# Sample-major pair buffers, filled from a second set of transposes

## What was changed

The pair buffers become sample-major: all the elements of one matmul lie next to each other in a partition, where before they were 32 elements apart. Both now have 32 columns for each sample, so a product has 128 columns and not 104, and the order of the fields is all the even ones (padded to 16), then all the odd ones. The events O, which were nothing on TensorE, become a second set of transposes of z, written into a side bank sample-major; ScalarE copies the high part from that bank and makes the half of it for pair_v, VectorE makes the low part and copies the high one. Those who read gram or the buffer z wait accordingly.

```diff
-    USES = [e for e in ORDER if e[0] not in "OR"]
+    USES = [e for e in ORDER if e[0] != "R"]
...
-        pair_u = sb("pair_u", [P, SIDES, QUAD, APART], f32r)
-        pair_v = sb("pair_v", [P, FIELDS, P], f32r)
+        pair_u = sb("pair_u", [P, APART, SIDES, QUAD], f32r)
+        pair_v = sb("pair_v", [P, APART, SIDES, QUAD], f32r)
...
+        def spot(pairs, k, par, q):
+            first, n = BATCHES[q]
+            at = QUAD // 2 * par + first
+            return pairs[k:k + K, :, :, at:at + n].rearrange("p m s f -> p s m f")
+
+        def turned_pairs(t, q, par):
+            n = BATCHES[q][1]
+            return bank(("O", t, q))[K * par:K * (par + 1), 0:n * P].rearrange(
+                "p (s m f) -> p s m f", s=SIDES, f=n)
+
+        def wanted(t, q, s):
+            of = bank(("G", t, q))[QUAD * s:QUAD * (s + 1), :].rearrange("p (m c) -> p m c", c=P)
+            of = of[:, :, QUAD * s:QUAD * (s + 1)].rearrange("p m (r k) -> p m r k", r=2)
+            rows, at = placed(q, s)
+            return gram[rows, at, :].rearrange("p m (k r) -> p m r k", r=2), of[:, :, :, 0:FP]
...
     # GpSimd, before a gather into z
-                        pool.wait_ge(transposed, count("TX", ("T", t - 2, q)))
+                        pool.wait_ge(pairs_turned, len(BATCHES) * (t - 2) + q + 1)
...
     # TensorE, bank_free
+                    elif kind == "O":
+                        pe.wait_ge(pairs_act, len(BATCHES) * t + q + 1)
+                        pe.wait_ge(pairs_dve, len(BATCHES) * t + q + 1)
...
+            def transpose_pairs(t, q):
+                first, n = BATCHES[q]
+                bank_free(("O", t, q))
+                turned_out = bank(("O", t, q))[:, 0:n * P].rearrange("p (b k) -> p k b", k=n)
+                for j in range(n):
+                    last = nc.tensor.transpose(turned_out[:, j, :],
+                                               z[:, t % 2, P * (first + j):P * (first + j + 1)], ident[:])
+                last.then_inc(pairs_turned, 1)
...
-                wide = SIDES * FIELDS
                 for g in range(GB):
-                    b = GB * q + g
                     last = nc.tensor.matmul(
-                        bank(("G", t, q))[0:SIDES * QUAD, wide * g:wide * (g + 1)],
-                        pair_u[:, :, :, b].rearrange("p s f -> p (s f)"),
-                        pair_v[:, :, b:P:APART].rearrange("p f s -> p s f"), start=True, stop=True)
+                        bank(("G", t, q))[:, P * g:P * (g + 1)],
+                        pair_u[:, GB * q + g, :, :].rearrange("p s f -> p (s f)"),
+                        pair_v[:, GB * q + g, :, :].rearrange("p s f -> p (s f)"), start=True, stop=True)
...
     # ScalarE, pair_operands
-                act.wait_ge(x_hi_done, count("TX", ("T", t, q)))
+                act.wait_ge(pairs_turned, len(BATCHES) * t + q + 1)
                 for par in range(2):
-                    f = slice(2 * first + par, 2 * (first + n), 2)
-                    high = x_hi[K * par:K * (par + 1), t % XS, first:first + n, :].bitcast(fp32)
-                    nc.scalar.mul(pair_v[0:K, f, :], high, 0.5)
-                    last = nc.scalar.copy(pair_u[0:K, :, f, :].rearrange("p s f b -> p f s b"),
-                                          high.rearrange("p f (s b) -> p f s b", s=SIDES))
-                last.then_inc(pairs_act, 1)
+                    high = nc.scalar.copy(spot(pair_u, 0, par, q), turned_pairs(t, q, par))
+                high.then_inc(pairs_hi, 1)
+                act.wait_ge(pairs_hi, len(BATCHES) * t + q + 1)
+                for par in range(2):
+                    half = nc.scalar.mul(spot(pair_v, 0, par, q), spot(pair_u, 0, par, q).bitcast(fp32), 0.5)
+                half.then_inc(pairs_act, 1)
...
     # VectorE, pair_operands
-                dve.wait_ge(x_lo_done, count("TX", ("T", t, q)))
+                dve.wait_ge(pairs_hi, len(BATCHES) * t + q + 1)
                 for par in range(2):
-                    f = slice(2 * first + par, 2 * (first + n), 2)
-                    part = slice(K * par, K * (par + 1))
-                    low = x_lo[part, t % XS, first:first + n, :]
-                    nc.vector.tensor_copy(pair_u[K:2 * K, :, f, :].rearrange("p s f b -> p f s b"),
-                                          low.rearrange("p f (s b) -> p f s b", s=SIDES))
-                    last = nc.vector.tensor_copy(pair_v[K:2 * K, f, :],
-                                                 x_hi[part, t % XS, first:first + n, :])
+                    nc.vector.tensor_tensor(spot(pair_u, K, par, q), turned_pairs(t, q, par),
+                                            spot(pair_u, 0, par, q), ALU.subtract)
+                    last = nc.vector.tensor_copy(spot(pair_v, K, par, q), spot(pair_u, 0, par, q))
                 last.then_inc(pairs_dve, 1)
...
     # both, read_pairs
-                        last = nc.scalar.copy(
-                            gram[rows, at, :],
-                            of.rearrange("p (m j) -> p m j", m=GB)[:, :, FIELDS * s:FIELDS * (s + 1)])
+                        to, of = wanted(t, q, s)
+                        last = nc.scalar.copy(to, of)
...
     # VectorE, make_tail
-                nc.vector.transpose(square[:], gram[:].rearrange("p m j -> p j m")).then_inc(turned, 1)
+                nc.vector.transpose(square[:].rearrange("p j (k r) -> p j r k", r=2),
+                                    gram[:].rearrange("p (r m) j -> p j r m", r=2)).then_inc(turned, 1)
```

More of the change, by code:

```diff
@@ L176, in product_interaction_mlp_kernel @@
         x_lo_done = sem("x_lo_done")
+        pairs_hi = sem("pairs_hi")
         pairs_act = sem("pairs_act")
+        pairs_turned = sem("pairs_turned")
         pairs_dve = sem("pairs_dve")
@@ L373, in _ @@
             PARTS = {"T": transpose_z, "G": pair_products, "R": lambda t, q: None,
-                     "X": lambda t, _: transpose_tail(t), "O": lambda t, q: None, "W": keep_warm}
+                     "X": lambda t, _: transpose_tail(t), "O": transpose_pairs, "W": keep_warm}
             pe.wait_ge(ident_done, 1)
@@ L422, in read_pairs @@
                     for s in range(SIDES):
-                        of = bank(("G", t, q))[QUAD * s:QUAD * (s + 1), 0:SIDES * FIELDS * GB]
-                        rows, at = placed(q, s)
-                        last = nc.scalar.copy(
-                            gram[rows, at, :],
-                            of.rearrange("p (m j) -> p m j", m=GB)[:, :, FIELDS * s:FIELDS * (s + 1)])
+                        to, of = wanted(t, q, s)
+                        last = nc.scalar.copy(to, of)
                     last.then_inc(gram_act, 1)
@@ L467, in _ @@
             nc.vector.memset(w2b[:, 1, 0:2], 0.0).then_inc(w2_zero, 1)
-            nc.vector.memset(pair_u[:, :, FIELDS:QUAD, :].bitcast(fp32), 0.0).then_inc(pad_zero, 1)
+            for pairs in (pair_u, pair_v):
+                pads = pairs[:].bitcast(fp32).rearrange("p m s (r k) -> p (m s) r k", r=2)
+                last = nc.vector.memset(pads[:, :, :, FP:], 0.0)
+            last.then_inc(pad_zero, 1)
             def split_piece(m):
@@ L506, in read_pairs @@
                     for s in range(SIDES):
[L507 to L511, removed]
+                        to, of = wanted(t, q, s)
+                        last = nc.vector.tensor_copy(to, of)
                     last.then_inc(gram_dve, 1)
```

## What the kernel has to compute

```python
# B = 1024 samples, 26 fields, K = 64; HID = 325 + 26*64 + 13 = 2002
sparse_embed = emb_tables[field_idx[None, :], x_sparse]      # B x 26 x 64
z = sparse_embed.reshape(B, 26 * 64)
gram = jnp.einsum('bik,bjk->bij', sparse_embed, sparse_embed)
inner = gram[:, iu, ju]                                      # 325 pairs i < j
dnn_in = jnp.concatenate([x_dense, z, inner], axis=-1)
h = relu(dnn_in @ w1 + b1)                                   # w1: 2002 x 2002
out = sigmoid(h @ w2 + b2)
```

## Where the time went without the edit

| what | us |
| --- | --- |
| median of three runs | 491.07 |
| the profiled execution, its own time | 491.97 |
| its span in the profile | 490.2 |
| TensorE busy (matmuls) | 462.7 |
| VectorE busy | 324.7 |
| ScalarE busy | 250.6 |
| GpSimd busy | 243.5 |
| pair products on TensorE (256) | 66.6 |
| transposes of z on TensorE (104) | 16.9 |

### One profiled run, no edit

How to read it: one execution, slowest core, us unless ns; L and a number is a source line. 1 busy time by engine, 2 the same in 40 slices (tenths; PEclk the granted TensorE clock), 3 DMA queues, 4 the chain that set the end, 5 groups by cost and what they waited for, 6 DMA issues and landing times.

```text
span 490.2 us, 6190 instructions
## 1 busy us (share of the span) xinstructions
PE 462.7 (94%) x2113; PEld 395.7 (81%) x2113; DVE 324.7 (66%) x724; ACT 250.6 (51%) x438; POOL 243.5 (50%) x215
## 2 busy tenths in 40 slices
PE   8668988989999999999999999999999999999996
PEld 8557867967898889888878888889788878888884
DVE  3477697686666984798577677876876684446422
ACT  2457657446452865385537553764386443433311
POOL 5777787777778887888888878200000000000000
PEclk9899589798989999999999999999999999999998
DMA  6978557645756665477546755562546347556400
GB/s 157 252 244 228 124 153 193 170 109 110 192 118 184 196 187 160 114 181 217 149 112 175 233 142 149 160 216 84 162 148 179 96 157 245 165 163 212 150 3 0
DMA packets 28751, 78.29 MB, mean 160 GB/s; under 512 B 7696, under 2 KB 7704, under 8 KB 28720
## 3 DMA queue, kind: packets, MB, share of 16 engines
q1 hardware_dynamic: 22064, 71.07, 46.4%
q0 software_dynamic: 6656, 6.83, 11.2%
HBM read 77.87 MB, written 0.00 MB: 159 GB/s over the span
## 4 chain that ended last, share of the span: by engine, by line
PE 71%; POOL 16%; issue 6%; DVE 5%; DMA 1%; ACT 0%; ACTq 0%
PE acc L361 20%; PE acc L362 20%; PE acc L345 20%; POOL z L267 16%; PE side L312 9%; PE side L297 2%; DVE tail L524 1%; DVE square L520 1%; DVE gram L509 1%; DMA z<-in_L_rec_emb_tables_dram,idx 1%; DVE weighed L552 1%; PE side L322 1%; DMA idx<-in_r_x_sparse_dram 1%; ACT L449 0%; DVE w_lo L474 0%
## 5 line engine op out<-in xcount | busy, mean ns | idle before, releaser
L267 POOL DMA_INDIRECT z<-in_L_rec_emb_tables_dram,idx x208 | 242.5, 1166 | 66.3 <-issue 63.1
L361 PE MATMUL acc<-w_hi,x_hi 128*128 128x502 f32 (+3 forms) x512 | 208.5, 407 | 1.4 <-ACT x_hi L401 1.3
L362 PE MATMUL acc<-w_lo,x_hi 128*128 128x502 f32 (+3 forms) x512 | 203.3, 397 | 0.0
L474 DVE TENSOR_TENSOR w_lo<-w_raw,w_hi 128x1002 fp32r<-128x1002 f32 (+1 forms) x139 | 164.1, 1201 | 44.8 <-ACT w_hi L396 43.7
L396 ACT CAST w_hi<-w_raw 128x1002 fp32r<-128x1002 f32 (+1 forms) x139 | 140.2, 1031 | 52.5 <-PE acc L345 47.1
L345 PE MATMUL acc<-w_hi,x_lo 128*128 128x502 f32 (+3 forms) x512 | 144.6, 393 | 0.0
L361 PEld LDWEIGHTS acc<-w_hi,x_hi 128*128 128x128 f32 (+1 forms) x512 | 99.4, 194 | 21.1 <-issue 1.9
L345 PEld LDWEIGHTS acc<-w_hi,x_lo 128*128 128x128 f32 (+1 forms) x512 | 98.1, 192 | 20.2
L362 PEld LDWEIGHTS acc<-w_lo,x_hi 128*128 128x128 f32 (+1 forms) x512 | 99.0, 193 | 18.3
L312 PEld LDWEIGHTS side<-pair_v,pair_u 128*128 128x128 f32 x256 | 67.5, 347 | 2.7 <-issue 1.7
L312 PE MATMUL side<-pair_v,pair_u 128*128 128x104 f32 x256 | 66.6, 439 | 1.4 <-DVE pair_v L497 1.4
(11 more groups left out here) (33 smaller groups left out, 110.8 us busy)
## 6 DMA issues: line engine op xcount, KB each, us to landing
w_raw<-in_L_rec_w_dram SPq DMA_DIRECT2D x131, 501.0 KB, 4.2
z<-in_L_rec_emb_tables_dram,idx POOLq DMA_INDIRECT x208, 3.8
w_raw<-in_L_rec_w_dram SPq DMA_DIRECT2D x8, 270.1 KB
w2b<-in_L_rec_w_dram SPq DMA_DIRECT2D x1, 501.0 KB, 7.0
w2b<-in_L_rec_w_dram SPq DMA_DIRECT2D x1, 500.0 KB, 8.5
w_raw<-in_L_rec_w_dram SPq DMA_DIRECT2D x8, 50.9 KB
w_raw<-in_L_rec_b_dram SPq DMA_DIRECT2D x8, 3.9 KB
idx<-in_r_x_sparse_dram SPq DMA_DIRECT2D x1, 104.0 KB, 2.5
```

The source lines that it names most:

```text
L267: pool.indirect_dma_start(out=z[:, t % 2, K * f:K * (f + 1)], out_offset=None, in_=emb_rows, in_offset=bass.IndirectOffsetOnAxis(ap=idx[:, ...
L361: nc.tensor.matmul(o, hi, wh, start=k == 0, stop=False)
L362: nc.tensor.matmul(o, hi, wl, start=False, stop=False)
L474: nc.vector.tensor_tensor(w_lo[0:rows, slot, :], w_raw[0:rows, m % RAW, :], w_hi[0:rows, slot, :], ALU.subtract).then_inc(w_lo_done, 1)
```

## Timing with the edit

The edit saved 0.63% of the run time.

The change made the kernel faster by 0.6%: the ratio to the kernel before is 0.9937, with a 95% interval of 0.9911 to 0.9963. The medians of 29 runs each are 491.37 us (485.81 to 494.04) and 492.60 us; they are over all runs, the ratio over the undisturbed ones. The profiled execution took 488.85 us, its span is 487.0 us; the one of the kernel before took 491.97 us. Single executions differ by more than the change gains, so what follows compares stretches within these two traces.

What follows compares the result with a forecast made beforehand. The prediction took TensorE to bound the kernel from about 115 us on, the gathers of z before that. Six tiles give 15 us, late operands lose 3: 491 - 15 + 3 = 479 us, 80% between 469 and 489.

Steps and rivals of the forecast that it cites:

- gaps between operand elements made the product slow: Pair products on TensorE: 128-byte gaps blamed for 0.236 us each; contiguous 0.11 us expected, removing 4.0 us a tile.
- the second transposes cost 1.5 us a tile: On TensorE: 13 added transposes of 0.11 us, 1.4 us, plus about 0.1 us of hand-over a tile; net gain 2.5 us.
- tiles 0 and 1 give nothing: Start of the kernel: savings there come ahead of tile 2's gathers, which still land near 110 us; nothing counted.
- operands which start behind the second transposes can be late by up to 1 us: ScalarE and VectorE start operands one turn, about 2.7 us, before the first product; six tiles lose perhaps 3 us.
- The strongest way to the other side: Products stay slow (fixed float32 cost below some width), transposes and late operands only add: 501 us; slower by over 0.5%: 0.08.

## Afterwards

### Why the prediction was right in direction and wrong in size

The forecast was 479 us, 469 to 489, from 491; measured were 491.4 against 492.6, a gain of 0.6% where 2.4% was forecast. In the two traces the gain is 3.2 us, all of it behind turn 30 (126.7 us), where the forecast's sum has 12.

- That gaps between operand elements made the product slow, and that a gapless one takes 0.11 us: right. It went from 0.236 to 0.105 us, 4.2 us a tile. A kernel with only the stationary operand made gapless had 0.11 us a product with a gapped moving operand, so the stationary operand is the one that counts; the mean of the products' weight loads fell from 347 to 209 ns, and to 198 ns in that kernel. The Trainium skill gives the time of a weight load by its number of columns alone (TensorE: Matmul & The Clock Gate, "LDWEIGHTS (loading the stationary operand)": "it's the 128 columns that matter"); here the number was 128 in both kernels and the load took 347 and 209 ns, so the measurement decides against that rule. Its page SBUF — State Buffer, under "Door 1: The DMA port swizzle", says that accesses which each go to another 16-byte line pay a penalty; the elements were 128 bytes apart, and the stationary operand agrees with it, while the moving one showed 0.11 us (104 columns) against 0.105 us (128 columns, no gaps), hardly any penalty.
- That the second transposes cost 1.5 us a tile: right. The turns that hold them grew by 1.37 to 1.43 us a tile, the same within 0.04 us whether or not anyone read what they wrote. But tile 2's lie before turn 30, so five tiles paid, 7 us, where the sum has 9.
- That tiles 0 and 1 give nothing, since the gathers set the pace there: right. At turn 30 both traces stand at 126.7 us. (In the traces of five other kernels it was 126.7 to 131.5 us, so that start varies by more than the change gained.)
- That operands which start behind the second transposes can be late by up to 1 us, 3 us in all: this is the step that failed. For the first products it was right in kind and too small: the first product turn of a tile took 4.6 us against 3.7, with TensorE idle for 0.6 to 0.7 us in each of six tiles, and the product turns lost 4.6 us in all. Its four operations of about 0.4 us took 0.44 to 0.69 us on average. And it left out what else waits in the same lists. ScalarE and VectorE take their work in order. With the operands at the head, waiting for TensorE, they stood idle for 3.98 and 3.75 us just ahead of a step boundary (turn 43, where the third step of the main product begins), and then came late to the reading of acc: TensorE waited 3.32 us for it, and turn 43 took 3.9 us more. The next turn took 1.8 us more, at half clock.
- What shows this is a kernel with products as fast, the same second transposes and about as much work on both engines (VectorE 6.6 us less), but operands that don't wait for those transposes. It took 481.1 us, and from turn 30 to the end 12.9 us less than the changed one (339.9 against 352.8 us): 4.6 in product turns, 5.2 at the boundary and 3.1 in two turns at half clock. The 4.6 us are shown, the same wait in every tile. At the boundary the trace shows the wait of 3.3 us behind the late lists; but a kernel without any second transposes also lost 3.2 us there (1.5 of waiting for acc, the rest at half clock), so how much of the 5.2 belongs to the operands stays open.
- Not in the sum at all: the tail's transposes, which wait for VectorE. VectorE's work between the last product and them hardly changes, and the products now leave it 1 us less for each two banks; 2.1 us in all, and 2.0 in the kernel of the last point.
- Not in the sum either: the clock. After turn 30 the changed kernel ran at half clock for 3.4 us (1.7 us lost, at the boundary) and for 6.8 us (3.1 us lost). Why it fell stays open. Each fall came behind idle time, the second after TensorE was idle for 1.65 us of 3; but two other kernels were idle for 1.6 us of 3 at the same place and kept their clock, the kernel before was idle for 1.1 us of 4 there and kept it too, and it had a fall at 142 us behind no wait.
- The strongest way to the other side that was named, products that don't get faster, didn't happen. Its 501 us don't follow from its own terms either: 104 transposes of 0.11 us and 3 us of late operands on top of 491 give 505.

The main cause of the small outcome: from turn 30 on the faster products were worth 25 us in the traces (the product turns got 20.4 shorter, and late operands cost 4.6 there; 1.5 of the 25 is there because the kernel before ran at half clock in one of them), and the second transposes took back 7. Of the 18 left, 4.6 were lost as the products waited for operands that ScalarE and VectorE could only start behind TensorE's second transposes, about 5 at one step boundary, where both engines had stood idle for the same transposes and then read acc late, 2.1 before the tail's transposes and 3.1 more at half clock. With only the stationary operand's layout changed and no second transposes the kernel took 472.3 us, 3.9% less than before.

### What to carry to other kernels

When a matmul of few columns is slower than its columns, look first for gaps in the stationary operand; repacking that one alone brought a product to 0.11 us, where both together gave 0.105, and it left the moving operand's copies cheap. When a change makes one engine's operands depend on another that used to run behind, price not only the wait of the consumer but all that stands behind the waiting work in each in-order list, above all at boundaries where the next step needs a reading from there. And a schedule fitted to slow instructions has to be set again when they become fast: the places that helped the changed kernel (0.985) made the old one slower (1.005).

### What the runs showed of the hardware

- The stationary operand's gaps of 128 bytes cost 0.126 us or more for each matmul with a 128x128 float32 stationary operand (0.236 against 0.11 us; its weight load took 347 ns on average with the gaps and 198 ns without). The same gaps in the moving operand cost next to nothing here: 0.11 us with them at 104 columns, 0.105 us without them at 128.
- The order in which ScalarE reads and writes matters too: a copy of 64x512 elements took 0.60 to 0.63 us in the old layout, and 1.14 us when it gathered four elements 512 bytes apart into neighbouring places; on VectorE the same went from 0.42 to 0.73 and 0.76 us.
- TensorE's clock fell to 0.50 for 3.4 or 6.8 us at a time, after 126.7 us once in the kernel before and twice in the kernel after; one such fall cost 1.5 us (142 us, before) or 3.1 us (390 us, after), the latter as much as the gain of the change in the traces.
